# Batch-norm statistics of a graph kernel: the running sum of v goes from VectorE to GpSimd in three of four iterations

## The chip, the cores and the metric

The kernel runs on one core of a Trainium2 chip. The metric is the device time of one execution, in microseconds. Its engines are TensorE (PE, matrix products), VectorE (DVE), ScalarE (ACT), GpSimd (POOL) and SyncE (SP, which here issues DMAs). Each has its own queue of instructions; they wait for one another through semaphores.

## What is computed

Four graph layers over 6250 nodes with 64 features and 200000 edges (32 features each). The change lies in the first, a gated convolution whose two products are batch-normalized over all edges:

```python
z = jnp.concatenate([node_feats[src], node_feats[dst], edge_feats], axis=1)
gate = jax.nn.sigmoid(_bn(z @ W_int + b_int, g_int, be_int))
upd = jax.nn.softplus(_bn(z @ W_upd + b_upd, g_upd, be_upd))
agg = jax.ops.segment_sum(gate * upd, dst, num_segments=N_NODES)
return jax.nn.softplus(node_feats + _bn(agg, g_bn, be_bn))

def _bn(x, gamma, beta):
    mu = jnp.mean(x, axis=0)
    var = jnp.mean(jnp.square(x - mu), axis=0)
    return gamma * (x - mu) * jax.lax.rsqrt(var + EPS) + beta
```

The mean and the variance need the sum of v = z @ W and the sum of its squares over all edges (the two halves, W_int and W_upd, lie side by side: 128 columns).

## The kernel before

The kernel is a row of stages, one behind the other, with a barrier of all engines between them. The edges have been sorted into blocks by an earlier stage; a batch is 8 chunks of 128 edges, and the edge loops run over 228 batches, which the code calls iterations (`it`; `i` is `it % 4`, `k` is `it // 4`). `each4` writes four iterations as the body of a loop.

The stage of the change is `stage_conv_stats`. An earlier stage has stored, for each edge, the part u of v that comes from the source node and the edge features. In every iteration of this stage

- SP loads u of the batch (L1117, four buffers, four iterations ahead), and stores the one-hot matrix of the target nodes and its transpose for later stages;
- DVE compares a row of numbers with the target indices in u, which makes the one-hot matrix (`hots`, L1148, two iterations ahead; both inputs lie in SBUF);
- PE transposes the one-hot matrix (L1214), ACT copies the transpose out of PSUM (L1189), and PE multiplies it with the node parts that ACT has staged (L150), into PSUM (L1226);
- DVE adds PSUM and u: this is v (L1165; one input in PSUM, one in SBUF);
- ACT squares v (L1198);
- DVE adds the squares of the iteration before to `square_acc` (`add_squares`, L1157), and v to `sum_acc` (L1172). Both inputs of each lie in SBUF. All four DVE instructions of an iteration work on 128 partitions by 1024 elements of fp32.

The order on DVE is thus onehot(n+2), v(n), squares(n-1), sum(n), and it holds through the queue: an instruction that waits holds all behind it. POOL has nothing to do in this stage. Later, PE adds `sum_acc` and `square_acc` over the partitions.

Two other stages serve for reading how POOL and DVE get on. In `stage_conv_spread` POOL issues an indirect DMA (L968), with an index per partition from SBUF, while DVE makes one-hots (L985) and splits the edge features (L989, L992). In `stage_masks` POOL issues indirect DMAs too (L1764), while DVE runs L1847 (an add of a PSUM tensor and an SBUF tensor), L1850 (a maximum and a product of two SBUF tensors) and L1852 (a reduction of one SBUF tensor).

Of the kernel before, what the change touches and what calls it, by code (L numbers as in the profile page):

```python
# [9 lines left out]
ALU = mybir.AluOpType  # L10
# [3 lines left out]
P = 128  # L14
# [18 lines left out]
C = 4  # L33
# [4 lines left out]
BATCH = 2 * C  # L38
KIT = IT // 4
# [1046 lines left out]
def stage_conv_stats(nc, m, dst3, sum_acc, square_acc):  # L1086

    W = 2 * F  # L1090
    ctx = Stage(nc)
    with ctx:
        def sem(n):
            return ctx.sem(f"ct_{n}")

        def sem4(n):
            return [sem(f"{n}{i}") for i in range(4)]

        def sb(n, s, d=fp32):
            return ctx.enter_context(nc.sbuf_tensor(f"ct_{n}", s, d))  # L1100
        u = sb("u", [P, 4, 2, UW])
        v = sb("v", [P, 2, BATCH, W])
        square = sb("square", [P, 2, BATCH, W])
        onehot = sb("onehot", [P, 4, BATCH, P], bf16)
        turned = sb("turned", [P, 4, BATCH, P], fp8)
        now = sb("now", [P, 4, 2, 3, W], bf16)
        staged = sem("staged")
        turn_ps = ctx.enter_context(nc.psum_tensor("ct_turn_ps", [P, BATCH, P], fp32))
        v_ps = [ctx.enter_context(nc.psum_tensor(f"ct_v_ps{j}", [P, BATCH, W], fp32)) for j in range(2)]
        came, hot_stored, turned_stored = sem4("came"), sem4("hot_stored"), sem4("turned_stored")  # L1110
        hot, turn, turned_s, spread, valued, squared, added, summed, gate = (sem(n) for n in (
            "hot", "turn", "turned_s", "spread", "valued", "squared", "added", "summed", "gate"))
        with nc.Block() as block:
            @block.sync
            def _(sp):
                def load(it, i):
                    sp.dma_start(u[:, i, :, :], m.rows_d[:, bass.ds(it * 2, 2), :]).then_inc(came[i], 16)  # L1117

                def step(it, i, k, more, s):
                    sp.wait_ge(hot, it + 1)  # L1120
                    sp.dma_start(m.hot_d[:, bass.ds(it * 2, 2), :], as_words(onehot[:, i, :, :])).then_inc(hot_stored[i], 16)
                    sp.wait_ge(turned_s, it + 1)
                    sp.dma_start(m.turned_d[:, bass.ds(it * 2, 2), :], as_words(turned[:, i, :, :])).then_inc(turned_stored[i], 16)
                    if isinstance(it, int):
                        return
                    sp.wait_ge(squared, it + 3)
                    load(it + 4, i)
                for i in range(4):
                    load(i, i)
                each4(sp, step)  # L1130
                for i in range(4):
                    sp.wait_ge(hot_stored[i], 16 * KIT + 16)
                    sp.wait_ge(turned_stored[i], 16 * KIT + 16)

            @block.vector
            def _(dve):
                dve.sem_inc(valued, 2)
                for i in range(4):
                    dve.sem_inc(hot_stored[i], 16)
                nc.vector.memset(square_acc[:], 0.0).then_inc(added, 1)  # L1140
                nc.vector.memset(sum_acc[:], 0.0).then_inc(summed, 1)
                nc.vector.memset(square[:, 1, :, :], 0.0).then_inc(added, 1)

                def hots(it, i, k):
                    dve.wait_ge(came[i], k * 16 + 16)
                    dve.wait_ge(hot_stored[i], k * 16 + 16)
                    dve.sem_inc(gate, 1)
                    nc.vector.tensor_tensor(onehot[:, i, :, :].rearrange("p (b c) n -> p b c n", c=C),  # L1148
                                            m.iota_p[:].unsqueeze(1).unsqueeze(1).to_broadcast([P, 2, C, P]),
                                            u[:, i, :, C * W:C * W + C].unsqueeze(3).to_broadcast([P, 2, C, P]),  # L1150
                                            ALU.is_equal).then_inc(hot, 1)

                def add_squares(it, j):
                    dve.wait_ge(squared, it + 3)
                    dve.wait_ge(added, it + 3)
                    dve.sem_inc(gate, 1)
                    nc.vector.tensor_tensor(square_acc[:], square_acc[:], square[:, j, :, :], ALU.add).then_inc(added, 1)  # L1157

                def step(it, i, k, more, s):
                    if look_ahead(it, 2):  # L1160
                        hots(it + 2, (i + 2) % 4, k + (i + 2) // 4)
                    dve.wait_ge(spread, it + 1)
                    dve.wait_ge(squared, it + 1)
                    dve.sem_inc(gate, 1)
                    nc.vector.tensor_tensor(v[:, i % 2, :, :].rearrange("p (b c) w -> p b (c w)", c=C),  # L1165
                                            v_ps[i % 2][:].rearrange("p (b c) w -> p b (c w)", c=C),
                                            u[:, i, :, 0:C * W], ALU.add).then_inc(valued, 1)
                    add_squares(it - 1, (i - 1) % 2)
                    dve.wait_ge(valued, it + 3)
                    dve.wait_ge(summed, it + 1)  # L1170
                    dve.sem_inc(gate, 1)
                    nc.vector.tensor_tensor(sum_acc[:], sum_acc[:], v[:, i % 2, :, :], ALU.add).then_inc(summed, 1)  # L1172
                hots(0, 0, 0)
                hots(1, 1, 0)
                each4(dve, step)
                add_squares(IT - 1, 1)

            @block.scalar
            def _(act):
                act.sem_inc(squared, 2)  # L1180
                table = Staged(nc, act, m.table_d, dst3, now, staged)
                for i in range(4):
                    act.sem_inc(turned_stored[i], 16)

                def turn_out(it, i, k):
                    act.wait_ge(turn, it + 1)
                    act.wait_ge(turned_stored[i], k * 16 + 16)
                    act.sem_inc(gate, 1)
                    nc.scalar.copy(turned[:, i, :, :], turn_ps[:], saturate=False).then_inc(turned_s, 1)  # L1189

                def step(it, i, k, more, s):
                    if more:
                        turn_out(it + 1, (i + 1) % 4, k + (i + 1) // 4)
                    act.wait_ge(valued, it + 3)
                    act.wait_ge(added, it + 2)
                    act.sem_inc(gate, 1)
                    nc.scalar.copy(m.map_d[:, bass.ds(it * 2, 2)], u[:, i, :, C * W + C])
                    nc.scalar.square(square[:, i % 2, :, :], v[:, i % 2, :, :]).then_inc(squared, 1)  # L1198
                    if look_ahead(it, 4):
                        table.copy(it + 4, i)  # L1200
                for i in range(4):
                    table.copy(i, i)
                turn_out(0, 0, 0)
                each4(act, step)

            @block.tensor
            def _(pe):
                def turn_in(it, i):
                    pe.wait_ge(hot, it + 1)
                    if not isinstance(it, int) or it > 0:  # L1210
                        pe.wait_ge(turned_s, it)
                    pe.sem_inc(gate, 1)
                    for t in range(BATCH):
                        last = nc.tensor.matmul(turn_ps[:, t, :], onehot[:, i, t, :], m.ident_b[:], start=True, stop=True)  # L1214
                    last.then_inc(turn, 1)

                def step(it, i, k, more, s):
                    if more:
                        turn_in(it + 1, (i + 1) % 4)
                    pe.wait_ge(turned_s, it + 1)  # L1220
                    pe.wait_ge(valued, it + 1)
                    pe.wait_ge(staged, it + 1)
                    pe.sem_inc(gate, 1)
                    for t in range(BATCH):
                        for n in range(3):
                            last = nc.tensor.matmul(v_ps[i % 2][:, t, :], turned[:, i, t, :], now[:, i, t // C, n, :],  # L1226
                                                    start=n == 0, stop=n == 2)
                    last.then_inc(spread, 1)
                turn_in(0, 0)
                each4(pe, step)  # L1230
# [963 lines left out]
```

## Time and profile before

| | us |
|---|---|
| median of 3 runs | 16416.49 (16396.19 to 16420.08) |
| the profiled execution | 16407.63 |
| its span in the profile | 16405.9 |
| the stage of the change, in the profile | 4699 to 5743 |

In the profile, each instruction has an engine, a line of the kernel, a start and a duration. A group gathers the instructions of one line, with busy time and mean duration, and behind the bar the idle time of the engine ahead of them with what ended it. A timeline gives single instructions in order of time. DMA issues stand on the queue of the engine that issues them; for POOL's indirect DMAs, the instruction is the making of the descriptors, which reads the indices.

### The profile page before, as it was taken

How to read it: one execution, taken by the hardware profiler on the slowest of the kernel's cores; microseconds unless marked ns; L12 is line 12 of the kernel's file. 1: busy time of each engine (PE TensorE's matmuls, PEld its weight loads, DVE VectorE, ACT ScalarE, POOL GpSimd, SP SyncE). 2: the span in 40 equal slices, each digit the busy share in tenths (PEclk: the TensorE clock that was granted, in tenths of full speed). 3: DMA queues.
4: the chain of work that ended last, by engine and by line, in shares of the span. 5: the costliest groups of instructions: out<-in, count | busy, mean ns of one | idle time of the engine just before them, and what ended most of it. 6: DMA issues, size and time to landing. Idle time of an engine off the chain costs nothing. (4 is left out here: it accounts for less than half of the span.)

```text
span 16405.9 us, 411716 instructions
## 1 busy us (share of the span) xinstructions
PE 8961.0 (55%) x144283; PEld 8148.9 (50%) x144294; DVE 7799.5 (48%) x15688; ACT 6834.3 (42%) x18320; POOL 5691.8 (35%) x5698
## 2 busy tenths in 40 slices
PE   6444444447765568855664454554544644544755
PEld 5333333337755567754554453444544534544634
DVE  4333333346689978714426614436334266144044
ACT  0111111108866679850052176541466621764500
POOL 2444444434510000006405416335246054163064
PEclk9955555559987778775586675676765866855955
DMA  3211111008866645564465574575754755744944
GB/s 129 63 63 63 63 63 51 17 13 309 314 226 203 201 163 184 164 239 157 115 244 175 164 270 159 154 253 174 233 196 157 246 171 170 265 156 137 326 164 129
DMA packets 1136260, 2764.36 MB, mean 168 GB/s; under 512 B 381504, under 2 KB 524864, under 8 KB 1013954
## 3 DMA queue, kind: packets, MB, share of 16 engines
q1 hardware_dynamic: 874030, 2133.68, 37.3%
q0 software_dynamic: 261760, 628.12, 13.6%
q8 instruction: 117, 1.92, 0.0%
q14 instruction: 77, 0.63, 0.0%
q10 hardware_dynamic: 276, 0.01, 0.0%
HBM read 1738.10 MB, written 1023.06 MB: 168 GB/s over the span
## 5 line engine op out<-in xcount | busy, mean ns | idle before, releaser
L495 POOL DMA_INDIRECT rows_s<-place_rec,place_index x1568 | 1519.0, 969 | 2011.2 <-DVEq L614 1345.0
L1764 POOL DMA_INDIRECT mask_cols<-cols_all,mask_index x1368 | 1315.4, 962 | 2437.2 <-ACT mask_index L1771 2066.1
L1902 POOL DMA_INDIRECT hop_x<-cols_all,hop_index x1368 | 1383.5, 1011 | 1787.2 <-ACT hop_index L1909 1448.3
L1958 PE MATMUL hop_sums_ps<-hop_parts,hop_onehot 128*128 128x64 bf16 x16416 | 1063.5, 237 | 1244.1 <-issue 863.0
L1958 PEld LDWEIGHTS hop_sums_ps<-hop_parts,hop_onehot 128*128 128x128 bf16 x16416 | 912.1, 127 | 1397.7 <-issue 1388.9
L1652 POOL DMA_INDIRECT sage_rows<-cols_all,sage_index x456 | 486.1, 1066 | 2933.6 <-ACT sage_index L1635 2803.3
L1934 DVE TENSOR_TENSOR hop_parts<-hop_parts 128x512 f32<-128x512 f32 x684 | 473.8, 693 | 2032.6 <-ACT hop_parts L1918 1152.8
L506 ACT COPY place_oh_turned<-place_turn_ps 100x1024 bf16<-100x1024 bf16 x197 | 199.4, 1012 | 2961.8 <-remote 2163.3
L1918 ACT ACTIVATE hop_parts<-hop_x,mask 128x64 f32<-128x64 f32 x5472 | 1375.1, 334 | 39.8 <-issue 39.7
L1847 DVE TENSOR_TENSOR mask_hidden<-mask_part_ps,mask_cols 128x512 f32<-128x512 f32 x684 | 470.2, 687 | 1687.0 <-DMA cm_v<-rows_all 707.3
L531 PE MATMUL place_same_ps<-place_oh_turned 100*128 100x128 bf16 x1568 | 198.0, 307 | 1753.2 <-ACT place_ohd_turned L507 1652.0
L150 ACT COPY mask_now<-row_part 128x192 bf16 x1368 | 411.0, 348 | 1691.6 <-DMA cm_v<-rows_all 1344.0
L531 PEld LDWEIGHTS place_same_ps<-place_oh_turned 100*128 100x128 bf16 x1568 | 151.5, 138 | 1781.0 <-issue 1781.0
L1818 PE MATMUL mask_part_ps<-mask_now,mask_turned 128*128 128x64 bf16 x16416 | 868.4, 231 | 243.7 <-issue 218.5
L1806 PE MATMUL mask_sums_ps<-mask_mask,mask_onehot 128*128 128x3 bf16 x5472 | 295.8, 170 | 1228.9 <-issue 1225.9
L1818 PEld LDWEIGHTS mask_part_ps<-mask_now,mask_turned 128*128 128x128 fp8e4 x16416 | 818.0, 124 | 282.6 <-issue 271.4
L1806 PEld LDWEIGHTS mask_sums_ps<-mask_mask,mask_onehot 128*128 128x128 bf16 x5472 | 233.3, 106 | 1301.9 <-issue 1294.8
L1652 POOL DMA_INDIRECT mlp_rows<-cols_all,mlp_index x456 | 478.8, 1050 | 818.0 <-ACT mlp_index L1635 686.6
L537 PE MATMUL place_slot_ps<-place_runs,place_ohd_turned 50*128 50x100 f32 x3136 | 729.9, 424 | 37.6 <-DVE run L565 37.6
L562 DVE COPY place_runs<-run 50x50 f32<-50x50 f32 x196 | 35.8, 183 | 1501.8 <-remote 1437.0
L537 PEld LDWEIGHTS place_slot_ps<-place_runs,place_ohd_turned 50*128 50x128 f32 x3136 | 683.0, 327 | 78.3 <-issue 78.3
L968 POOL DMA_INDIRECT rows_all<-cs_u,cs_index x456 | 491.4, 1078 | 612.0 <-DVE cs_u L1005 317.0
(390 smaller groups left out, 27834.7 us busy)
## 6 DMA issues: line engine op xcount, KB each, us to landing
cols_all<-att_in_rows SPq DMA_DIRECT2D x171, 1024.0 KB
mask_onehot<-hot_s SPq DMA_DIRECT2D x171, 1024.0 KB
cols_all<-hop_in_rows SPq DMA_DIRECT2D x171, 1024.0 KB
hop_onehot<-hot_s SPq DMA_DIRECT2D x171, 1024.0 KB
rows_all<-blank SPq DMA_DIRECT2D x76, 1551.0 KB
ct_u<-rows_all SPq DMA_DIRECT2D x228, 517.0 KB
cm_v<-rows_all SPq DMA_DIRECT2D x228, 512.0 KB, 3.5
att_in_turned<-turned_d SPq DMA_DIRECT2D x171, 512.0 KB
```

The lines of the kernel that those rows point to most:

```text
L495: nc.gpsimd.indirect_dma_start(m.rows_s.rearrange("p n w -> (p n) w"), bass.IndirectOffsetOnAxis(index[:, j, t:t + 1], 0), rec[:, j, t, :] ...
L537: last = nc.tensor.matmul(slot_ps[:, t, 0:2 * NBK], ohd_turned[:, h, t, :], runs[:, t, :], start=True, stop=True)
L968: nc.gpsimd.indirect_dma_start(rows_d, bass.IndirectOffsetOnAxis(index[:, i, b:b + 1], 0), u[:, i, b, :], None).then_inc(scattered[i], 16)
L1652: nc.gpsimd.indirect_dma_start(rows[:, s * 4 + i, b * C * F:(b + 1) * C * F], None, table_rows, bass.IndirectOffsetOnAxis(index[:, s * 4 + ...
L1764: nc.gpsimd.indirect_dma_start(cols[:, s * 4 + i, b, :], None, table, bass.IndirectOffsetOnAxis(index[:, s * 4 + i, b:b + 1], 0)).then_inc ...
L1806: last = nc.tensor.matmul(block_of(sums, blocks[t // C]), onehot[:, s, h, t, :], mask3[:, s, h * BATCH + t, :], start=False, stop=False)
L1818: last = nc.tensor.matmul(part_ps[i][:, t, :], turned[:, s, i, t, :], now[:, i, t // C, n, :], start=n == 0, stop=n == 2)
L1847: nc.vector.tensor_tensor(hidden[:, j, :, :].rearrange("p (b c) f -> p b (c f)", c=C), part_ps[i][:].rearrange("p (b c) f -> p b (c f)", c ...
L1902: nc.gpsimd.indirect_dma_start(x[:, s * 4 + i, b * C:(b + 1) * C, :].rearrange("p c f -> p (c f)"), None, table, bass.IndirectOffsetOnAxis ...
L1918: last = nc.scalar.activation(parts[:, i, 0, t * F:(t + 1) * F], x[:, s * 4 + i, t, :], ACT.Copy, scale=mask[:, bass.ds(it * BATCH + t, 1)])
L1934: nc.vector.tensor_tensor(rest, whole, upper(whole), ALU.subtract).then_inc(halved, 1)
L1958: last = nc.tensor.matmul(block_of(sums, blocks[t // C]), onehot[:, s, i, t, :], upper(parts[:, i, q, t * F:(t + 1) * F]), start=False, st ...
```

## The change

`v` gets four buffers in place of two, one for each `i`. For i = 1, 2, 3 POOL adds v to a sum of its own, `sum_pool`, which it clears at first; for i = 0 DVE adds v to `sum_acc` as before. At the end DVE adds `sum_pool` to `sum_acc`. Semaphores `pooled`, one for each i, tell that POOL's add is done: DVE waits for the one of four iterations ago ahead of v(n), and POOL for its own add before.

```diff
@@ -1099,7 +1099,8 @@
         def sb(n, s, d=fp32):
             return ctx.enter_context(nc.sbuf_tensor(f"ct_{n}", s, d))
         u = sb("u", [P, 4, 2, UW])
-        v = sb("v", [P, 2, BATCH, W])
+        v = sb("v", [P, 4, BATCH, W])
+        sum_pool = sb("sum_pool", [P, BATCH, W])
         square = sb("square", [P, 2, BATCH, W])
         onehot = sb("onehot", [P, 4, BATCH, P], bf16)
         turned = sb("turned", [P, 4, BATCH, P], fp8)
@@ -1108,6 +1109,7 @@
         turn_ps = ctx.enter_context(nc.psum_tensor("ct_turn_ps", [P, BATCH, P], fp32))
         v_ps = [ctx.enter_context(nc.psum_tensor(f"ct_v_ps{j}", [P, BATCH, W], fp32)) for j in range(2)]
         came, hot_stored, turned_stored = sem4("came"), sem4("hot_stored"), sem4("turned_stored")
+        pooled = sem4("pooled")
         hot, turn, turned_s, spread, valued, squared, added, summed, gate = (sem(n) for n in (
             "hot", "turn", "turned_s", "spread", "valued", "squared", "added", "summed", "gate"))
         with nc.Block() as block:
@@ -1161,19 +1163,40 @@
                         hots(it + 2, (i + 2) % 4, k + (i + 2) // 4)
                     dve.wait_ge(spread, it + 1)
                     dve.wait_ge(squared, it + 1)
+                    if i > 0:
+                        dve.wait_ge(pooled[i], k + 1)
                     dve.sem_inc(gate, 1)
-                    nc.vector.tensor_tensor(v[:, i % 2, :, :].rearrange("p (b c) w -> p b (c w)", c=C),
+                    nc.vector.tensor_tensor(v[:, i, :, :].rearrange("p (b c) w -> p b (c w)", c=C),
                                             v_ps[i % 2][:].rearrange("p (b c) w -> p b (c w)", c=C),
                                             u[:, i, :, 0:C * W], ALU.add).then_inc(valued, 1)
                     add_squares(it - 1, (i - 1) % 2)
-                    dve.wait_ge(valued, it + 3)
-                    dve.wait_ge(summed, it + 1)
-                    dve.sem_inc(gate, 1)
-                    nc.vector.tensor_tensor(sum_acc[:], sum_acc[:], v[:, i % 2, :, :], ALU.add).then_inc(summed, 1)
+                    if i == 0:
+                        dve.wait_ge(valued, it + 3)
+                        dve.wait_ge(summed, k + 1)
+                        dve.sem_inc(gate, 1)
+                        nc.vector.tensor_tensor(sum_acc[:], sum_acc[:], v[:, i, :, :], ALU.add).then_inc(summed, 1)
                 hots(0, 0, 0)
                 hots(1, 1, 0)
                 each4(dve, step)
                 add_squares(IT - 1, 1)
+                for i in range(1, 4):
+                    dve.wait_ge(pooled[i], KIT + 1)
+                dve.wait_ge(summed, KIT + 1)
+                nc.vector.tensor_tensor(sum_acc[:], sum_acc[:], sum_pool[:], ALU.add)
+
+            @block.gpsimd
+            def _(pool):
+                for i in range(2):
+                    pool.sem_inc(pooled[i + 1], 1)
+                nc.gpsimd.memset(sum_pool[:], 0.0).then_inc(pooled[3], 1)
+
+                def step(it, i, k, more, s):
+                    if i > 0:
+                        pool.wait_ge(valued, it + 3)
+                        pool.wait_ge(pooled[(i + 1) % 3 + 1], k + 1 + (i > 1))
+                        pool.sem_inc(gate, 1)
+                        nc.gpsimd.tensor_tensor(sum_pool[:], sum_pool[:], v[:, i, :, :], ALU.add).then_inc(pooled[i], 1)
+                each4(pool, step)
 
             @block.scalar
             def _(act):
@@ -1195,7 +1218,7 @@
                     act.wait_ge(added, it + 2)
                     act.sem_inc(gate, 1)
                     nc.scalar.copy(m.map_d[:, bass.ds(it * 2, 2)], u[:, i, :, C * W + C])
-                    nc.scalar.square(square[:, i % 2, :, :], v[:, i % 2, :, :]).then_inc(squared, 1)
+                    nc.scalar.square(square[:, i % 2, :, :], v[:, i, :, :]).then_inc(squared, 1)
                     if look_ahead(it, 4):
                         table.copy(it + 4, i)
                 for i in range(4):
```

## Rows read from the trace of the kernel before

**Rows 1.** The page: the span, and the busy time of each engine

```profile
span 16405.9 us, 411716 instructions
PE 8961.0 (55%) x144283; PEld 8148.9 (50%) x144294; DVE 7799.5 (48%) x15688; ACT 6834.3 (42%) x18320; POOL 5691.8 (35%) x5698
```

**Rows 2.** Steady stretch: busy us (instructions) of PE, PEld, DVE, ACT, POOL; clock; DMA share; GB/s

```profile
4760.00:5700.00 940.00, 549.48 (x6633) 511.05 (x6634) 940.00 (x830) 594.65 (x1035) 0.00 (x0) 0.77 0.69 203
```

**Rows 3.** Groups by line in that stretch: four of DVE, and PE's transposes

```profile
L1165 DVE TENSOR_TENSOR ct_v<-ct_v_ps,ct_u 128x1024 f32<-128x1024 f32 x208 | 250.7, 1205 | 0.0
L1148 DVE TENSOR_TENSOR ct_onehot<-iota_p,ct_u 128x1024 bf16<-128x1024 f32 x208 | 250.7, 1205 | 0.0
L1172 DVE TENSOR_TENSOR sum_acc<-sum_acc,ct_v 128x1024 f32<-128x1024 f32 x207 | 249.7, 1206 | 0.0
L1157 DVE TENSOR_TENSOR square_acc<-square_acc,ct_square 128x1024 f32<-128x1024 f32 x207 | 248.9, 1202 | 0.0
...
L1214 PE MATMUL ct_turn_ps<-ident_b,ct_onehot 128*128 128x128 bf16 x1664 | 150.6, 244 | 391.9 <-DVE ct_onehot L1148 391.9
```

**Rows 4.** Timeline of DVE in this stage: start us, duration us, instruction

```profile
5203.59 1.21 DVE L1148 TENSOR_TENSOR ct_onehot<-iota_p,ct_u 128x1024 bf16<-128x1024 f32 x1
5204.73 1.21 DVE L1165 TENSOR_TENSOR ct_v<-ct_v_ps,ct_u 128x1024 f32<-128x1024 f32 x1
5205.86 1.20 DVE L1157 TENSOR_TENSOR square_acc<-square_acc,ct_square 128x1024 f32<-128x1024 f32 x1
5206.99 1.21 DVE L1172 TENSOR_TENSOR sum_acc<-sum_acc,ct_v 128x1024 f32<-128x1024 f32 x1
5208.13 1.21 DVE L1148 TENSOR_TENSOR ct_onehot<-iota_p,ct_u 128x1024 bf16<-128x1024 f32 x1
```

**Rows 5.** Lines of the mask stage: duration in ns, min/median/max, first and last start

```profile
L1764 POOL DMA_INDIRECT mask_cols<-cols_all,mask_index x1368: 940/946/1461, 8560.6 to 13948.6; - x196
...
L1850 DVE SCALAR_TENSOR_TENSOR mask_hidden<-mask_hidden,att x684: 691/692/766, 8570.4 to 13971.8; 128x512 f32<-128x512 f32 x171
...
L1847 DVE TENSOR_TENSOR mask_hidden<-mask_part_ps,mask_cols x684: 678/691/693, 8569.7 to 13971.1; 128x512 f32<-128x512 f32 x171
...
L1852 DVE TENSOR_REDUCE mask_logit<-mask_hidden x684: 685/686/689, 8571.1 to 13972.5; 128x8 f32<-128x512 f32 x171
```

**Rows 6.** Timeline of POOL in the mask stage

```profile
8621.16 0.95 POOL L1764 DMA_INDIRECT mask_cols<-cols_all,mask_index  x1 [1.72 <-issue]
8622.42 1.43 POOL L1764 DMA_INDIRECT mask_cols<-cols_all,mask_index  x1 [0.30 <-issue]
```

**Rows 7.** Timeline of DVE at that place

```profile
8622.33 0.69 DVE L1850 SCALAR_TENSOR_TENSOR mask_hidden<-mask_hidden,att 128x512 f32<-128x512 f32 x1
```

**Rows 8.** Timeline of POOL some 37 us later

```profile
8659.41 0.95 POOL L1764 DMA_INDIRECT mask_cols<-cols_all,mask_index  x1 [0.30 <-issue]
```

**Rows 9.** Timeline of DVE at that place

```profile
8659.37 0.76 DVE L1850 SCALAR_TENSOR_TENSOR mask_hidden<-mask_hidden,att 128x512 f32<-128x512 f32 x1
```

**Rows 10.** Timeline of POOL in the spread stage

```profile
3704.13 1.16 POOL L968 DMA_INDIRECT rows_all<-cs_u,cs_index  x1 [2.54 <-DVE cs_u L1005]
```

**Rows 11.** Timeline of DVE at that place

```profile
3702.64 0.68 DVE L1005 COPY cs_u<-cs_u_ps 128x512 f32<-128x512 f32 x1
3703.24 1.21 DVE L985 TENSOR_TENSOR cs_onehot<-iota_p,cs_rec 128x1024 bf16<-128x1024 f32 x1
3704.38 0.42 DVE L989 TENSOR_TENSOR cs_e<-cs_rec 128x256 f32<-128x256 f32 x1
```

**Rows 12.** Groups of POOL by line over the whole span

```profile
L325 POOL MEMSET blank<- 128x3102 f32 x1 | 3.6, 3563 | 0.0
...
L243 POOL TENSOR_SCALAR_AFFINE_SELECT ident<-ident 128x128 f32<-128x128 f32 x1 | 0.3, 292 | 0.2 <-POOL spare L240 0.2
...
L2182 POOL MEMSET const-float32-0.0<- 128x1 f32 x1 | 0.1, 98 | 0.3 <-issue 0.3
```

**Rows 13.** Timeline of ACT in the stage of the change

```profile
5206.16 0.19 ACT L1197 CAST map_d<-ct_u 128x2 f32 x1 [1.68 <-DVE ct_v L1165]
```

## The prediction

> **What bounds the kernel now.** I read four things, in this order. First the page: the profiled execution has a span of 16405.9 us and VectorE (DVE) is busy 48% of it [rows 1]; that average says nothing of the stage that the change touches. Second, the busy times of that stage's steady stretch: in 940 us DVE is busy 940.00 us, ScalarE (ACT) 594.65, TensorE (PE) 549.48 and GpSimd (POOL) nothing, and the DMA engines are busy 69% [rows 2]. So in this stage DVE is the bound, without a gap. Third, the groups of DVE in that stretch: four instructions per iteration, onehot, v, the adding of the squares and the adding of v, each 128x1024 and 1.20 to 1.21 us by the records, 207 or 208 times [rows 3]. They overlap by some 0.07 us: in the timeline they start 1.13 or 1.14 us apart (5203.59, 5204.73, 5205.86, 5206.99, 5208.13) [rows 4]. An iteration is 5208.13 - 5203.59 = 4.54 us; I use 4.53 = 940/207.5, so 1.13 per instruction. Of 228 iterations that is 1033 us. The same group table says that PE's transposes wait for onehot (391.9 us) [rows 3]: PE follows DVE.
>
> Were only DVE to be relieved, the others would allow shorter iterations: per iteration ACT needs 594.65/207.5 = 2.87 us, PE 549.48/207.5 = 2.65, the DMA engines 0.69 x 4.53 = 3.13. All are below the 3 x 1.13 = 3.39 us that would remain on DVE.
>
> **What decides: do POOL and DVE get at SBUF at the same time?** POOL runs no arithmetic on tensors of this size anywhere in this kernel. But in other stages it issues indirect DMAs, for each of which it reads its indices from SBUF, and there the trace shows how it gets on with DVE. In the mask stage such an instruction takes 0.95 us at the median, 1.46 at most [rows 5]. Read one of the long ones beside DVE: POOL starts at 8622.42 and takes 1.43 us where its neighbour takes 0.95; at 8622.33 DVE had begun L1850, which reads two tensors in SBUF, and ran it until 8623.02 [rows 6, 7]. 8623.02 + 0.83 = 8623.85 is POOL's end: it stood still until the DVE instruction was through, and then did the rest. The other way round: POOL starts at 8659.41, just 0.04 us after L1850 has begun at 8659.37, takes its usual 0.95, and L1850 takes 0.76 instead of 0.69 [rows 8, 9]: now DVE waits for POOL's short read. L1847 reads one input from PSUM and one from SBUF, and L1852 has a single input: neither is ever over 0.693 us, where L1850 goes up to 0.766 [rows 5]. So whoever comes first keeps the other out, if DVE reads two SBUF tensors; with one it does not matter.
>
> Who wins when both wait? In the spread stage DVE runs L985 (3703.24, 1.21 us) with L989 directly behind it (3704.38, before L985 has ended); both read two SBUF tensors. POOL starts at 3704.13, in L985, and ends at 3705.29 [rows 10, 11]. L985 ends at 3704.45; 3704.45 + 0.84 = 3705.29. POOL got in between the two; had it waited for L989 too (its end: 3704.80), it would have ended at 3705.64. So a POOL instruction that waits already goes ahead of the next DVE instruction. The same picture, an end 0.84 us behind that of L985, recurs in 198 of the 456 DMAs of this line.
>
> **The change part by part.**
> - Off DVE: in three of four iterations the adding of v (L1172), 171 x 1.13 = 193 us less work.
> - Onto POOL: 171 adds of 128x1024 fp32 with two SBUF inputs. No row shows one. From below: a memset of 3102 elements takes 3.56 us, 1.15 ns each, so 1.27 us with 0.1 us of fixed time (a memset of one element) for 1024 elements that are only written. One step nearer: affine_select, which reads and writes 128 elements, takes 0.29 us, (0.292 - 0.098)/128 = 1.5 ns each [rows 12]; eight such are 2.34 us, and with two inputs each read at 1.5 ns the add is 2 x 1.55 + 0.1 = 3.2 us. I take 2.3 us, the eight, between a single read at 1.5 ns and two; ends 1.27 and 3.2. Some 0.1 us of it is start, so it reads SBUF for about 2.2.
> - Where that lies: the add of iteration n can begin when v(n) is done. DVE's next instruction is the squares of n-1 (two SBUF inputs); it starts 0.07 us before v(n) ends and runs 1.13 us more. ACT starts 0.22 us after the end of v (5206.16 against 5204.73 + 1.21) [rows 4, 13]; POOL's DMA came 0.81 us after the copy that released it (3703.32 to 3704.13) [rows 10, 11]. By either, POOL stands waiting before the squares end, and goes ahead of onehot(n+3), which has two SBUF inputs also. Onehot is held for 2.2 + 0.07 = 2.27 us; v(n+1), which could have run beside POOL, is queued behind it. So DVE loses 2.27 us per add in place of the 1.13 that it saved: +1.14 us x 171 = +195 us. With 1.27 us per add it is (1.17 + 0.07 - 1.13) x 171 = +19 us, with 3.2 it is +349.
> - New waits: DVE waits ahead of v(n) for POOL's add of n-4. POOL works 3 x 2.3 = 6.9 us in four iterations (over 18 us), so that add is long done: 0; behind this wait v, the squares and PE's next products are queued, which would all stop if POOL fell three adds behind. POOL's wait for its own add before: 0, as it idles between. Nothing else is on POOL's queue in this stage [rows 2]. The clearing of POOL's sum lies beside DVE's own clearing. Four buffers for v in place of two: no instruction more.
> - End: one more DVE add (1.13) and the last add of POOL, 1.2 us more than the one it replaces: +2 us.
> Sum: +197 us. Against the profiled execution (16407.63 us: span 16405.9 and 1.7 around it) that is 16604.6; its median of three is 16416.49, 9 us above, so the forecast for a median is 16613 us.
>
> The Trainium skill, "SBUF — State Buffer", section "Who interferes with whom", says of this what the rows above show for short reads alone: a VectorE instruction with two SBUF inputs and a GpSimd instruction that reads SBUF exclude each other, and the second stands for the whole of the first. No run here shows yet that a long POOL add holds DVE throughout. Its "GPSIMD Engine Reference", section "Performance versus the Vector engine", gives 4497 ns for an add of 2048 fp32 elements on GpSimd; half of that, an estimate of 2.25 us, would make the sum +188 us, and no row of before has such an add.
>
> **The rivals.**
> 1. POOL's add runs beside v. If POOL is later than I think (its add asks over 1.13 us after v has ended, the squares being through), or DVE's next instruction goes first after all, onehot runs and POOL gets in as v starts, which needs one SBUF input only. Then the squares behind v wait until POOL is done: 2 x 1.13 + 2.27 = 4.53 us per iteration, what it was: +0, and +2 at the end, 16418 us. With 1.27 per add 3 x (2.26 + 1.24) + 4.53 = 15.0 per four, -176 us; with 3.2 it is +154. For it: 0.81 us is not far from 1.13, and an add may need longer to start than a DMA. Against: L985 and L989, where POOL went first. Chance 0.16.
> 2. The add does not hold DVE: POOL's reads are held off and let in bit by bit, or share the port. Then DVE runs three instructions in three of four iterations: 3 x 3.39 + 4.53 = 14.7 us in place of 18.12 per four, -3.39 x 57 = -193 us + 2: 16225 us; in part, if each delays the other somewhat, up to about 16380. It decides if a POOL add leaves DVE's three instructions below 1.5 us on average. For it: the only reads of POOL that the trace shows are short, so that nothing tells whether a long one is one hold or many; ACT, PE and DMA leave room. Against: DVE's own instruction is one hold of its whole length [rows 6, 7]. Chance 0.22.
> 3. POOL holds DVE as in the forecast, at another length: within the forecast, +19 to +349.
>
> **How the numbers follow.** Forecast (POOL waits for the squares, then holds onehot) 0.62, rival 1 0.16, rival 2 0.22. About 0.2%, 33 us, is what a measurement of this kernel tells from no change. Slower by more: 0.58 from the forecast and 0.05 from rival 1, 0.63. Faster: 0.22 from rival 2 and 0.04 from rival 1, 0.26. Within: 0.04 from the forecast (short adds) and 0.07 from rival 1, 0.11. The forecast's own range is 16440 to 16700 (adds of 1.3 to 2.8 us). Eight in ten need some of rival 2 too, its upper half: 16300 to 16700 leaves out its full gain (about 0.14) and adds over 2.8 us (0.04).
>
> **What would show it.** In the changed kernel's stage: DVE busy throughout, but onehot no longer 1.2 us: about 3.4 in three of four, and v still 1.2. POOL's adds 2.3 us plus their wait for the squares, each from before the end of the squares. Four iterations in about 21.5 us rather than 18.1. Rival 1: onehot 1.2 us and the squares 2.3. Rival 2: all three about 1.2, four iterations in 14.7 us. I am wrong if POOL's add leaves onehot alone, or takes under 1.3 us.

## The result and the profile after

The changed kernel takes 16580.75 us (median of 6 runs), the kernel before, run beside it, 16396.92 (6 runs): ratio 1.011, with a 95% interval from 1.0097 to 1.0123. It is slower by 184 us, by the interval 159 to 202, where +197 was forecast.

The page of the changed kernel answers to rows 1: DVE's busy time has gone up by 168 us, although it has 170 instructions fewer. The third line is the page's group of POOL's adds: count, busy time, mean ns, idle time ahead of them.

```profile
span 16568.1 us, 412286 instructions
...
PE 9069.6 (55%) x144283; PEld 8256.6 (50%) x144294; DVE 7967.6 (48%) x15518; ACT 6840.0 (41%) x18320; POOL 6228.0 (38%) x5870
...
L1198 POOL TENSOR_TENSOR ct_sum_pool<-ct_sum_pool,ct_v 128x1024 f32<-128x1024 f32 x171 | 529.7, 3097 | 683.6 <-DVE ct_v L1169 683.4
```

The stage's steady stretch by windows (columns as in rows 2) answers to rows 2: DVE is still all but without a gap, but does 663 instructions in 1080 us where it did 830 in 940.

```profile
4780.00:5860.00 1080.00, 620.12 (x6525) 578.90 (x6523) 1076.22 (x663) 585.20 (x1020) 472.92 (x154) 0.68 0.59 174
```

The groups of that stretch, for rows 3 (L1150 is onehot, L1169 v, L1159 the squares, L1237 PE's transposes): v and the squares have kept their 1.21 us, onehot has gone from 1.205 us to a mean of 2.789 (one in four has no add of POOL beside it). PE waits for onehot as before.

```profile
L1150 DVE TENSOR_TENSOR ct_onehot<-iota_p,ct_u 128x1024 bf16<-128x1024 f32 x204 | 569.0, 2789 | 3.8 <-DMA ct_u<-rows_all 1.8
...
L1169 DVE TENSOR_TENSOR ct_v<-ct_v_ps,ct_u 128x1024 f32<-128x1024 f32 x204 | 246.8, 1210 | 0.0
L1159 DVE TENSOR_TENSOR square_acc<-square_acc,ct_square 128x1024 f32<-128x1024 f32 x204 | 246.3, 1208 | 0.0
...
L1237 PE MATMUL ct_turn_ps<-ident_b,ct_onehot 128*128 128x128 bf16 x1632 | 169.9, 267 | 459.9 <-DVE ct_onehot L1150 459.9
```

The timeline of DVE and then of POOL shows one iteration, for rows 4.

```profile
5201.28 1.21 DVE L1169 TENSOR_TENSOR ct_v<-ct_v_ps,ct_u 128x1024 f32<-128x1024 f32 x1
5202.41 1.21 DVE L1159 TENSOR_TENSOR square_acc<-square_acc,ct_square 128x1024 f32<-128x1024 f32 x1
5203.55 3.37 DVE L1150 TENSOR_TENSOR ct_onehot<-iota_p,ct_u 128x1024 bf16<-128x1024 f32 x1
5206.84 1.21 DVE L1169 TENSOR_TENSOR ct_v<-ct_v_ps,ct_u 128x1024 f32<-128x1024 f32 x1
...
5202.75 3.08 POOL L1198 TENSOR_TENSOR ct_sum_pool<-ct_sum_pool,ct_v 128x1024 f32<-128x1024 f32 x1 [2.48 <-DVE ct_v L1169]
```

v is done at 5202.49, and POOL's add starts 0.26 us later, in the middle of the squares. They end at 5203.62, the add at 5205.83. Onehot, behind the squares, needs 1.21 us for its work and ends at 5206.92: by that it got to work at 5205.71, 2.09 us after the squares' end. These 2.09 us are called the hold below. An iteration with POOL's add takes 5206.84 - 5201.28 = 5.56 us, 1.03 more than the 4.53 of before.

### The profile page after: what moved, and what is told of

Read it like the earlier page. It is cut to its first block and busy times, and to the rows that moved or that the text cites. A ratio compares the mean times of both kernels' runs of the same rounds, so it can differ in the third digit from the quotient of the medians.

```text
span 16568.1 us, 412286 instructions
## 1 busy us (share of the span) xinstructions
PE 9069.6 (55%) x144283; PEld 8256.6 (50%) x144294; DVE 7967.6 (48%) x15518; ACT 6840.0 (41%) x18320; POOL 6228.0 (38%) x5870
## 5 line engine op out<-in xcount | busy, mean ns | idle before, releaser
L1198 POOL TENSOR_TENSOR ct_sum_pool<-ct_sum_pool,ct_v 128x1024 f32<-128x1024 f32 x171 | 529.7, 3097 | 683.6 <-DVE ct_v L1169 683.4
```

Source lines behind the costliest of these rows:

```text
L1198: nc.gpsimd.tensor_tensor(sum_pool[:], sum_pool[:], v[:, i, :, :], ALU.add).then_inc(pooled[i], 1)
```

## Experiments

The theory: a DVE instruction with two SBUF inputs and POOL's add exclude each other, and the one that waits goes next; so onehot stands while POOL reads. Two rivals: the added waits and semaphores cost the time; or any work of POOL slows DVE. Each ratio is to the kernel before, run on the same chip (the chips differ: before took 16155.61 to 16396.92 us).

**One SBUF input for onehot**, and the same in the kernel before as its control:

```diff
+        iota_ps = ctx.enter_context(nc.psum_tensor("ct_iota_ps", [P, P], fp32))
...
+                nc.vector.tensor_copy(iota_ps[:], m.iota_p[:]).then_inc(iota_there, 1)
+                dve.wait_ge(iota_there, 1)
...
-                                            m.iota_p[:].unsqueeze(1).unsqueeze(1).to_broadcast([P, 2, C, P]),
+                                            iota_ps[:].unsqueeze(1).unsqueeze(1).to_broadcast([P, 2, C, P]),
```

> The changed kernel, but onehot reads the row of numbers from PSUM instead of SBUF (copied there once), so that it has one SBUF input. Theory (POOL's add and a DVE instruction with two SBUF inputs exclude each other): onehot takes 1.2 us beside POOL's add instead of 3.37, an iteration takes 3.4 us in place of 5.55 wherever POOL adds, 171 x 2.16 = 369 us less than the changed kernel: about 16215 us, ratio to before 0.988 to 0.990; if PE or the DMAs become the bound at 3.6 us per iteration, 0.991. Rival (the time is lost to the added waits, or POOL's traffic slows every DVE instruction by SBUF use): as the changed kernel, 1.011, onehot still over 3 us.

> The kernel before, with onehot reading the row of numbers from PSUM: no POOL in the stage. Theory: 1.000, onehot 1.2 us as before; a gain of the run with the changed kernel then isn't due to PSUM itself. Rival (an input in PSUM is faster or slower by itself): onehot differs from 1.205 us by more than 0.03 us, 7 us of the whole or more.

Measured: 0.9948 (0.9933 to 0.9963) with the change, 1.001 (1.0 to 1.0019) without. Without POOL the input in PSUM makes onehot no faster:

```profile
L1152 DVE TENSOR_TENSOR ct_onehot<-ct_iota_ps,ct_u 128x1024 bf16<-128x1024 f32 x110 | 135.0, 1227 | 0.0
```

The groups of DVE with the change, from 4800 to 5500 us (the second number behind the first bar is the mean in ns), and one add of POOL with the DVE instructions beside it:

```profile
L1154 DVE TENSOR_TENSOR ct_onehot<-ct_iota_ps,ct_u 128x1024 bf16<-128x1024 f32 x168 | 205.5, 1223 | 64.1 <-DMA ct_u<-rows_all 62.5
L1163 DVE TENSOR_TENSOR square_acc<-square_acc,ct_square 128x1024 f32<-128x1024 f32 x169 | 205.4, 1216 | 0.0
...
5203.26 1.22 DVE L1163 TENSOR_TENSOR square_acc<-square_acc,ct_square 128x1024 f32<-128x1024 f32 x1
5204.56 1.23 DVE L1154 TENSOR_TENSOR ct_onehot<-ct_iota_ps,ct_u 128x1024 bf16<-128x1024 f32 x1
...
5203.60 3.08 POOL L1202 TENSOR_TENSOR ct_sum_pool<-ct_sum_pool,ct_v 128x1024 f32<-128x1024 f32 x1 [5.49 <-DVE ct_v L1173]
```

Onehot is back at 1.22 us with the same adds on POOL, the same waits and the same semaphores: it runs from 5204.56 to 5205.79, inside the add, which ends at 5206.68. The place of one input decides, and both rivals fall. The squares, with two SBUF inputs, still hold the add, whose 3.08 us are those of the changed kernel. But the gain is half of what was expected. DVE now has idle time, ahead of onehot, until the load of u lands. The timelines of DVE and of SP's queue in the same run:

```profile
5202.13 1.22 DVE L1173 TENSOR_TENSOR ct_v<-ct_v_ps,ct_u 128x1024 f32<-128x1024 f32 x1
...
5206.83 1.22 DVE L1163 TENSOR_TENSOR square_acc<-square_acc,ct_square 128x1024 f32<-128x1024 f32 x1
5209.03 1.22 DVE L1154 TENSOR_TENSOR ct_onehot<-ct_iota_ps,ct_u 128x1024 bf16<-128x1024 f32 x1 [0.99 <-DMA ct_u<-rows_all]
...
5204.90 0.35 SPq L1121 DMA_DIRECT2D ct_u<-rows_all  x1
```

The load that this onehot needs was issued at 5204.90, behind the squaring of the v of 5202.13, and took 4.1 us. 168 iterations in 700 us are 4.17 us each in place of the (3 x 3.39 + 4.53)/4 = 3.68 that DVE alone would allow.

**Where the add stands.** POOL waits for the onehot that it would hold, and so starts with v:

```diff
                         pool.wait_ge(valued, it + 3)
+                        pool.wait_ge(hot, min(it + 4, IT) if isinstance(it, int) else it + 4)
```

> The changed kernel, but POOL's add of iteration n also waits for onehot(n+3), the instruction that it held, so that it starts as v(n+1) does. Theory: POOL starts 0.26 us after onehot's end and reads from 0.13 us later for 2.1 us; v runs beside it (1.13 us), the squares behind v are held until 2.5 us after onehot's end, then squares and onehot, 1.13 each: 4.76 us per iteration in place of 5.55, +39 us on the kernel before, ratio 1.002 (1.001 to 1.004); onehot 1.2 us, squares about 2.6. Rival (the price is POOL's add wherever it stands): 1.011.

Measured: 1.0046 (1.0032 to 1.0059). DVE, then POOL:

```profile
5205.83 1.23 DVE L1169 TENSOR_TENSOR ct_v<-ct_v_ps,ct_u 128x1024 f32<-128x1024 f32 x1
...
5209.31 1.21 DVE L1150 TENSOR_TENSOR ct_onehot<-iota_p,ct_u 128x1024 bf16<-128x1024 f32 x1
5210.45 1.21 DVE L1169 TENSOR_TENSOR ct_v<-ct_v_ps,ct_u 128x1024 f32<-128x1024 f32 x1
5211.58 2.64 DVE L1159 TENSOR_TENSOR square_acc<-square_acc,ct_square 128x1024 f32<-128x1024 f32 x1
...
5215.28 1.21 DVE L1169 TENSOR_TENSOR ct_v<-ct_v_ps,ct_u 128x1024 f32<-128x1024 f32 x1
...
5210.78 2.36 POOL L1199 TENSOR_TENSOR ct_sum_pool<-ct_sum_pool,ct_v 128x1024 f32<-128x1024 f32 x1 [2.47 <-DVE ct_onehot L1150]
```

As rival 1 of the prediction described, the hold has moved from onehot to the squares, of 2.64 us, and v, with an input in PSUM, runs beside POOL at 1.21. The same add at another place loses less than half as much. The expected range ended at 1.004, just inside the measured interval; the two iterations between these starts of v, 4.62 and 4.83 us, bracket the expected 4.76. And the add by itself, with nothing to wait for (v beside it has one SBUF input), takes 2.36 us.

**Writing without reading.**

```diff
-                        nc.gpsimd.tensor_tensor(sum_pool[:], sum_pool[:], v[:, i, :, :], ALU.add).then_inc(pooled[i], 1)
+                        nc.gpsimd.memset(sum_pool[:], 0.0).then_inc(pooled[i], 1)
```

> The changed kernel, but POOL clears its sum where it added v: same waits and semaphores, 128x1024 written, nothing read (the sum of three quarters of v is left out). Theory (what is shared is a way of reading): nothing is held, onehot 1.2 us, three DVE instructions in 3.4 us, 171 x 2.16 = 369 us less than the changed kernel, ratio to before 0.988 to 0.990. Rival 1 (waits and semaphores cost it): 1.011. Rival 2 (POOL's writing excludes DVE too): onehot is held for the 1.2 to 1.3 us of a memset, 1.001.

Measured: 0.9954 (0.994 to 0.9968), as with the row of numbers in PSUM. The groups from 4900 to 5400 us, and one memset with the DVE instruction beside it:

```profile
L1150 DVE TENSOR_TENSOR ct_onehot<-iota_p,ct_u 128x1024 bf16<-128x1024 f32 x121 | 148.0, 1223 | 44.4 <-DMA ct_u<-rows_all 42.6
...
L1198 POOL MEMSET ct_sum_pool<- 128x1024 f32 x90 | 85.7, 952 | 413.3 <-DVE ct_v L1169 413.3
...
5206.22 1.22 DVE L1159 TENSOR_TENSOR square_acc<-square_acc,ct_square 128x1024 f32<-128x1024 f32 x1
...
5206.54 0.95 POOL L1198 MEMSET ct_sum_pool<- 128x1024 f32 x1 [2.62 <-DVE ct_v L1169]
```

POOL writes as much as before. A memset of 0.95 us is through before onehot starts, so onehot's 1.22 us by itself would not tell whether writing excludes DVE. The squares tell it: they read two SBUF tensors, the memset starts inside them and ends at 5207.49, 0.05 us behind them, and neither is longer for it, where POOL's add was held until the squares' end. It is POOL's reading that excludes DVE. The idle time ahead of onehot is again that of the load; the expected gain is missed for the same reason.

**Half the size, and two halves.** First POOL adds half of v alone; then all of it in two instructions, as shown here:

```diff
+                        nc.gpsimd.tensor_tensor(sum_pool[:, 0:C, :], sum_pool[:, 0:C, :], v[:, i, 0:C, :], ALU.add)
+                        nc.gpsimd.tensor_tensor(sum_pool[:, C:BATCH, :], sum_pool[:, C:BATCH, :], v[:, i, C:BATCH, :], ALU.add).then_inc(pooled[i], 1)
```

> The changed kernel, but POOL adds only the first half of v (128x512 instead of 128x1024; the other half of its sum is left out). Theory (onehot is held as long as POOL reads): the hold of 2.1 us halves to 1.05, onehot goes from 3.37 to about 2.3 us, an iteration with POOL's add from 5.55 to 4.5 us, which is what it was before: ratio 0.999 to 1.001. Rival (a fixed price for each change of hands, whatever the size): onehot stays above 3 us, 1.011.

> The changed kernel, but POOL adds v in two instructions of 128x512 instead of one of 128x1024; the same sum, one semaphore after the second. Theory (whoever waits gets in at the other's end): onehot waits for the first half alone, 1.0 us, and gets in ahead of the second; the second runs beside v, which has an input in PSUM, and is through as the squares begin. Onehot 2.2 us instead of 3.37, an iteration with POOL's add 3 x 1.13 + 1.0 = 4.4 us, 171 x 0.13 = 22 us less than before: ratio 0.998 to 1.000. Rival (POOL keeps SBUF from one instruction to the next, or it is the whole of POOL's reading that counts): onehot 3.4 us, 1.011 or a little more.

Measured: 1.0001 (0.9991 to 1.0011) for half, and 1.0001 (0.9992 to 1.001) for two halves. With half, by the timeline of DVE, then POOL:

```profile
5203.77 1.21 DVE L1159 TENSOR_TENSOR square_acc<-square_acc,ct_square 128x1024 f32<-128x1024 f32 x1
5205.15 2.04 DVE L1150 TENSOR_TENSOR ct_onehot<-iota_p,ct_u 128x1024 bf16<-128x1024 f32 x1 [0.17 <-DMA ct_u<-rows_all]
...
5204.10 2.00 POOL L1198 TENSOR_TENSOR ct_sum_pool<-ct_sum_pool,ct_v 128x512 f32<-128x512 f32 x1 [2.47 <-DVE ct_v L1169]
```

The squares end at 5204.98, onehot at 5207.19, and so it works from 5205.98 on: a hold of 1.00 us (in the first 0.17 of it onehot waited for its load as well), half of 2.09. The hold goes with the size of the add. With two halves:

```profile
5203.85 1.21 DVE L1169 TENSOR_TENSOR ct_v<-ct_v_ps,ct_u 128x1024 f32<-128x1024 f32 x1
5204.99 1.21 DVE L1159 TENSOR_TENSOR square_acc<-square_acc,ct_square 128x1024 f32<-128x1024 f32 x1
5206.31 2.10 DVE L1150 TENSOR_TENSOR ct_onehot<-iota_p,ct_u 128x1024 bf16<-128x1024 f32 x1
5208.33 1.21 DVE L1169 TENSOR_TENSOR ct_v<-ct_v_ps,ct_u 128x1024 f32<-128x1024 f32 x1
...
5205.27 2.05 POOL L1198 TENSOR_TENSOR ct_sum_pool<-ct_sum_pool,ct_v 128x512 f32<-128x512 f32 x1 [0.21 <-DVE ct_v L1169]
5207.28 2.25 POOL L1199 TENSOR_TENSOR ct_sum_pool<-ct_sum_pool,ct_v 128x512 f32<-128x512 f32 x1
```

Onehot waits for the first half only and goes ahead of the second, which stands until onehot ends at 5208.41 and then runs beside v. The same work of POOL, cut in two, costs nothing on balance: whoever waits gets in at the other's end, in both directions. The ratio lies at the upper end of what was expected, since an iteration took 4.48 us here (5203.85 to 5208.33, by the starts of v) rather than 4.4.

**One input for POOL.**

```diff
+                        nc.gpsimd.tensor_single_scalar(sum_pool[:], v[:, i, :, :], 1.0, ALU.mult).then_inc(pooled[i], 1)
```

> The changed kernel, but POOL writes v times 1.0 to its sum in place of adding it: one SBUF input instead of two, same size (the adding up of three quarters of v is left out). Theory in its first form (what counts is the data that POOL reads): half the hold, onehot 2.3 us, ratio 0.999 to 1.001. Second form (what counts is how long the instruction runs, at 1.5 ns per element as affine_select, 1.5 us): onehot 2.8 us, 1.005. Rival (only an add with two inputs excludes DVE): onehot 1.2 us, 0.995 as with the memset.

Measured: 0.9969 (0.9958 to 0.998): none of the three ratios that were expected. DVE, then POOL, in the steady stretch and at the stage's end, where no onehot is left:

```profile
5204.43 1.21 DVE L1159 TENSOR_TENSOR square_acc<-square_acc,ct_square 128x1024 f32<-128x1024 f32 x1
5205.99 1.62 DVE L1150 TENSOR_TENSOR ct_onehot<-iota_p,ct_u 128x1024 bf16<-128x1024 f32 x1 [0.36 <-DMA ct_u<-rows_all]
...
5647.62 1.21 DVE L1159 TENSOR_TENSOR square_acc<-square_acc,ct_square 128x1024 f32<-128x1024 f32 x1
...
5204.72 3.54 POOL L1198 TENSOR_SCALAR ct_sum_pool<-ct_v 128x1024 f32<-128x1024 f32 x1 [0.70 <-DVE ct_v L1169]
...
5648.69 2.77 POOL L1198 TENSOR_SCALAR ct_sum_pool<-ct_v 128x1024 f32<-128x1024 f32 x1 [0.18 <-POOL ct_sum_pool L1198]
```

At the stage's end POOL's multiplication ends at 5651.46, 2.63 us behind the squares; its work is longer than the add's 2.36. In the steady stretch it ends at 5208.26, 2.62 us behind the squares, so onehot did not delay it. Onehot ends at 5207.61 and so worked from 5206.40 on: kept out until 0.76 us behind the squares' end (5205.64). For two inputs the hold is 2.09 us of 2.36, for one 0.76 of 2.6. So the hold doesn't go with the length of POOL's instruction, and with half the inputs it is less than half. Why one input keeps DVE out for so little of its time stays open.

**What held the gain back, and a version that beats both.** SP may load the next u once ACT has copied the map out of it, ahead of the squaring rather than behind it. This was run in three kernels: the one with the row of numbers in PSUM; that one with all four adds of v on POOL; and the kernel before.

```diff
-                    sp.wait_ge(squared, it + 3)
+                    sp.wait_ge(mapped, it + 1)
                     load(it + 4, i)
...
-                    nc.scalar.copy(m.map_d[:, bass.ds(it * 2, 2)], u[:, i, :, C * W + C])
+                    nc.scalar.copy(m.map_d[:, bass.ds(it * 2, 2)], u[:, i, :, C * W + C]).then_inc(mapped, 1)
```

> The kernel with onehot's numbers in PSUM and POOL adding three of four, and SP may load the next u as soon as ACT has copied the map out of it, instead of after the squares, 1.05 us earlier. Theory (with DVE relieved, the load is what onehot waits for, 4.1 us after its issue): that wait of up to 1.3 us per iteration goes, iterations with POOL's add take 3.4 to 3.6 us instead of about 4.0, ratio 0.988 to 0.991. Rival (the DMA engines are short of bandwidth, at a share of 0.78, so an earlier issue lands no earlier): as without the early load, 0.995.

> As the one with the early load, but POOL adds v in all four iterations, DVE none. Theory: DVE has three instructions in each iteration, 3.4 us, POOL's add of 2.35 us lies beside onehot and v; the loads allow 3.5 to 3.6 us: 228 x 0.95 = 217 us less than before, ratio 0.986 to 0.989. Rival (the DMAs hold an iteration at 4.1 us as in the kernel without the early load): 0.994.

> The kernel before, with the earlier load of u alone. Theory: DVE is busy without a gap there and never waits for the load, so nothing changes: 0.999 to 1.001. Rival (what the kernel with all adds on POOL and the early load gained comes from the early load): 0.995 or less.

Measured: 0.9934 (0.9918 to 0.9951), 0.9912 (0.9895 to 0.9928) and 0.9996 (0.9986 to 1.0007). The first two gained less than expected. The interval of the first overlaps that of the kernel without the early load (0.9933 to 0.9963), so the ratios don't show what the early load gives; the traces do. All 228 v of one execution without it, then with it (the two times joined by "to" are the first and the last start), and onehot's group with it, from 4900 to 5400 us:

```profile
L1173 DVE TENSOR_TENSOR ct_v<-ct_v_ps,ct_u x228: 1214/1215/1226, 4582.1 to 5524.3; 128x1024 f32<-128x1024 f32 x114
...
L1173 DVE TENSOR_TENSOR ct_v<-ct_v_ps,ct_u x228: 1210/1212/1226, 4715.5 to 5609.7; 128x1024 f32<-128x1024 f32 x114
...
L1154 DVE TENSOR_TENSOR ct_onehot<-ct_iota_ps,ct_u 128x1024 bf16<-128x1024 f32 x127 | 154.9, 1219 | 16.7 <-DMA ct_u<-rows_all 15.3
```

From the first v to the last the stage takes 942.2 us without the early load and 894.2 with it, 48 us less. The wait for the load has gone from 62.5 us in 700 to 15.3 in 500. With all four adds on POOL, the groups from 4900 to 5400 us:

```profile
L1189 POOL TENSOR_TENSOR sum_acc<-sum_acc,ct_v 128x1024 f32<-128x1024 f32 x131 | 404.0, 3084 | 98.3 <-DVE ct_v L1170 98.3
L1170 DVE TENSOR_TENSOR ct_v<-ct_v_ps,ct_u 128x1024 f32<-128x1024 f32 x131 | 159.1, 1215 | 11.9 <-PE ct_v_ps L1240 9.0 <-POOL sum_acc L1189 2.6
...
L1152 DVE TENSOR_TENSOR ct_onehot<-ct_iota_ps,ct_u 128x1024 bf16<-128x1024 f32 x130 | 158.9, 1222 | 35.0 <-DMA ct_u<-rows_all 33.7
...
L1228 PE MATMUL ct_turn_ps<-ident_b,ct_onehot 128*128 128x128 bf16 x1043 | 89.2, 235 | 207.8 <-ACT ct_turned L1203 176.4 <-DVE ct_onehot L1152 30.4 <-issue 0.8
```

An iteration takes 500/131 = 3.82 us; 3.5 to 3.6 were expected. The wait for the load has not gone: 33.7 us of 500, and PE now waits for ACT more than for DVE. So the load was one bound, and not the only one; the DMA engines are busy 85% here, at 241 GB/s. Whether it is their load or the chain over ACT and PE that keeps the last 0.4 us was not tried. Still the version is 0.9% faster than the kernel before and, by the two ratios, some 2% faster than the changed one. By itself the earlier load does nothing, as the kernel before shows: in the steady stretch DVE doesn't wait for it there.

## Why the prediction was right, and where a step was off

- The bound: right. DVE was busy 1076.22 of 1080 us in the changed kernel as well.
- POOL and DVE exclude each other, read from some 0.5 us of delay in POOL's DMAs [rows 5 to 9]: right, and shown both ways, by taking away an SBUF input of DVE and by taking away POOL's reading.
- Who goes next, read from L985 and L989 [rows 10, 11]: right. POOL went ahead of onehot, and with two halves onehot went ahead of POOL.
- The add was set at 2.3 us from eight times the affine_select [rows 12]; by itself it took 2.36. That it came so near was in part luck: prices of the same kind gave 1.27 us for writing 1024 elements, where the memset took 0.95, and 1.5 us for the multiplication with one input, which took 2.6.
- The hold was mis-sized: 2.27 us counted from onehot's start, against 2.09 + 0.07 = 2.16 measured. With that term the sum is 171 x (2.16 - 1.13) = +176 us in place of +195. The two traces give +170 from the first v to the last (1027.8 and 1197.7 us), and 3 more behind it, where the last squares were held also. The measured times, +159 to +202, don't tell this from the forecast's +197; the timelines do.
- New waits at 0: right; no group of DVE after waits for POOL in the steady stretch.
- What failed is the statement that the others would allow iterations of 3.39 us. ACT's, PE's and the DMA engines' busy times were each put against 3.39 us, and these say how much work fits into an iteration, not how long one load is under way. A load of u is issued behind the squaring and, in the run with the row of numbers in PSUM, took 4.1 us to land, and onehot waited for that as soon as DVE was relieved: 4.17 us an iteration where 3.68 were free on DVE. Rival 2's 193 us of gain were thus never there to be had by freeing DVE alone: the memset, which holds nothing, gained 0.46%, some 75 us. The forecast's own sum did not use this term.
- Rival 1 described the kernel with the add behind onehot: squares held, v beside POOL. There the second iteration read above took 4.83 us rather than 4.53, as POOL starts 0.33 us after v does, and the prediction let both start together; the whole came to 0.46% more rather than nothing.
- The add held onehot until 0.12 us before its own end. The exclusion that the Trainium skill states in "SBUF — State Buffer", section "Who interferes with whom", agrees with that. That the second stands for the whole of the first did not hold for POOL's multiplication with one input, which kept onehot out for 0.76 us of its 2.6; there the measurement decides. Half of the 4497 ns in the Trainium skill's "GPSIMD Engine Reference", section "Performance versus the Vector engine", was an estimate of 2.25 us; the add took 2.36.

## What to carry to other kernels

Before moving elementwise work from VectorE to GpSimd, list which VectorE instructions beside it read two SBUF tensors: here each of them and GpSimd's add took turns, and the add, at twice VectorE's time (2.36 us against 1.21), is paid in full unless something with one SBUF input runs beside it. Putting one operand of the neighbour into PSUM, cutting GpSimd's instruction in two, or moving it by a semaphore changed that price from +1.1% to a gain of 0.5%, to nothing, and to +0.5% here. And a gain counted from busy times needs one more look, at how long each load takes from its issue to its landing, and at what it is issued behind.

## What the runs showed that was not expected

- A GpSimd multiplication by a constant, with one input of 128x1024 fp32, takes 2.6 us, longer than the add of two inputs with 2.36, and yet keeps VectorE out for only 0.76 us; a memset of that size takes 0.95 us and does not keep it out at all.
- The delay of the indirect DMAs on GpSimd by VectorE, up to 0.5 us each in the kernel before [rows 5 to 7], fits this same exclusion, at work on the reading of an index per partition; no run tested it.
